# Leaky ReLU of attention logits as one parametric-ReLU activation, with rebuilt engine orders

## What was changed

Each X step's bank is read by one ScalarE activation `Prelu` with slope 0.2, which also frees the bank; VectorE takes the negated maximum of the row from it, and the exponential no longer negates. The cost table of the list schedule gets other numbers, the leans are given by item and layer and by node pair, and the seeded random term is dropped, so all engine orders differ.

```diff
-LEAN = [266837, 6451, 31895, 25523, 12278, 7484, 89381, 11169, 6555]
+LEAN = [[1207982, -128020, 441212], [-273769, -807937, 560275], ...]
+PAIR_LEAN = [-54529, -48423, -81203, -479207, -1242002, 192926, -45503, -75526]
...
-            task("pool", ("xsplit", p), 3156, *deps, ...)
+            task("pool", ("xsplit", p), 2050, *deps, ...)
...
-                task("pe", ("gates_h", g, c, gate), 654, *deps)
+                task("pe", ("gates_h", g, c, gate), 708, *deps)
...
-                task("pe", ("gates_u", g, c, gate), 654, *deps)
+                task("pe", ("gates_u", g, c, gate), 708, *deps)
...
-                task("pool", ("split", g, c), 1764, ...)
+                task("pool", ("split", g, c), 1250, ...)
...
-            spent = {"T": cost(0, 214), "P": 696, "R": cost(54, 55), "X": 707 if layer == 1 else cost(54, 167),
-                     "Y": 427 if layer == 1 else cost(0, 107), "A": 1640 if layer == 1 else cost(0, 427)}[kind]
+            spent = {"T": cost(0, 218), "P": 748 if layer == 1 else 718, "R": cost(184, 55), "X": 862 if layer == 1 else cost(0, 375),
+                     "Y": 436 if layer == 1 else cost(0, 109), "A": 1792 if layer == 1 else cost(0, 432)}[kind]
...
             elif kind == "X" and layer == 1:
                 task("act", part, 478, me("pe"))
-                task("dve", part, 1330, me("act"))
-                drain[b] = of("dve", *part, lag=LAT - 730)
+                task("dve", part, 600, me("act"))
+                drain[b] = me("act")
...
+def leaning(part):
+    what, *arg = part
+    if what == "att":
+        q, j = arg[0], arg[1]
+        return LEAN[q][CONTENT[ITEMS[q][2]][j][0] - 1]
+    if what in ("norm0", "apply0"):
+        return LEAN[arg[0]][0]
+    if what in ("agg", "gates_h", "gates_u", "gru", "split", "turn"):
+        return PAIR_LEAN[SLOTS[arg[0]][0]]
+    return 0
...
-    urgency = {t: level[t] + shake * next(draw) + (LEAN[t[1][1]] if t[1][0] in ("att", "norm0", "apply0") else 0) for t in T}
+    urgency = {t: level[t] + leaning(t[1]) for t in T}
...
-                    act.activation(e, bank[:, 0:w * P], ACT.Copy, scale=-SLOPE).then_inc(scaled_ready[s], 1)
+                    act.activation(e, bank[:, 0:w * P], ACT.Prelu, alpha=SLOPE).then_inc(drained(q, j)[0], 1)
...
-                        last = act.activation(e, e, ACT.Exp, scale=-1.0, bias=mtop[s][u % 2][:, h:h + 1])
+                        last = act.activation(e, e, ACT.Exp, bias=mtop[s][u % 2][:, h:h + 1])
...
-                    dve.wait_ge(scaled_ready[s], nth(q, i, graphs=2, each=2))
-                    dve.scalar_tensor_tensor(e, b, -1.0, e, ALU.mult, ALU.min).then_inc(taken[0], 1)
                     dve.wait_ge(*taken)
-                    dve.tensor_reduce(mtop[s][u % 2][:, 0:w], e, AX.X, ALU.min).then_inc(mtop_ready[s], 1)
+                    dve.tensor_reduce(mtop[s][u % 2][:, 0:w], prob[s][u % 2][:, 0:w, :], AX.X, ALU.max, negate=True).then_inc(mtop_ready[s], 1)
```

More of the change, by code:

```diff
@@ L108 @@
 IDENT_READY = 1600
-SEED, SHAKE = 545, 0
-LEAN = [266837, 6451, 31895, 25523, 12278, 7484, 89381, 11169, 6555]
+LEAN = [[1207982, -128020, 441212], [-273769, -807937, 560275], [-252517, 63374, 185861], [1252819, 46010, 896606], [-79990, 406953, -1262535], [66689, -104268, -803207], [716205, -81997, -1118402], [-80391, 157597, -73392], [394982, -1240428, 79150]]
+PAIR_LEAN = [-54529, -48423, -81203, -479207, -1242002, 192926, -45503, -75526]
 LOADS = (["wT_0", "wih_0", "wih_1", "wih_2", "xT_0", "vectors", "whh_0", "whh_1", "whh_2", "x_0", "adj_0", "xT_1", "x_1", "adj_1", "wT_1", "wT_2", "bias1"]
@@ L185, in tasks @@
         else:
-            task("pool", ("xsplit", p), 3156, *deps, of("pool", "xsplit", p - 1, lag=0) if p > NS else (None, 0))
+            task("pool", ("xsplit", p), 2050, *deps, of("pool", "xsplit", p - 1, lag=0) if p > NS else (None, 0))
         task("dve", ("edges", p), 202, loaded(f"adj_{p}"), *([of("pe", "agg", SLOT[p - NR, LAYERS - 1])] if p >= NR else []),
@@ L205, in tasks @@
             deps += [loaded(f"x_{p}"), of("dve", "edges", p)]
-        task("pe", ("agg", g), 872, *deps)
+        task("pe", ("agg", g), 892, *deps)
         task("act", ("agg", g), 478, of("pe", "agg", g))
@@ L237, in tasks @@
             if it < LAYERS - 1:
-                task("pool", ("split", g, c), 1764, of("dve", "gru", g, c), of("pe", "gates_h", g, KC - 1, GATES - 1),
+                task("pool", ("split", g, c), 1250, of("dve", "gru", g, c), of("pe", "gates_h", g, KC - 1, GATES - 1),
                      *([of("pool", "split", g, 0, lag=0)] * c))
-        task("pe", ("turn", g), 427, *[of("dve", "gru", g, c) for c in range(KC)], *node_free("turn", g))
+        task("pe", ("turn", g), 436, *[of("dve", "gru", g, c) for c in range(KC)], *node_free("turn", g))
         if it < LAYERS - 1:
@@ L251, in tasks @@
         more = POOL_APPLY * (n - 1)
-        task("pool", ("norm0", q), 1122 + more, of("dve", "norm0", q))
+        task("pool", ("norm0", q), 1350 + more, of("dve", "norm0", q))
         task("act", ("apply0", q), 493, of("pool", "norm0", q, lag=LAT - more))
@@ L317, in tasks @@
                 task("act", part, cost(50, 107), me("pe"))
-                task("dve", part, cost(260, 270), me("act"))
-                drain[b] = of("dve", *part, lag=LAT - 60 - n * 200)
+                task("dve", part, cost(70, 135), me("act"))
+                drain[b] = me("act")
                 task("act", name(1), cost(0, 386), me("dve"))
@@ L328, in tasks @@
                 if u == n - 1:
-                    task("pool", part, 1122 + more, me("dve"))
+                    task("pool", part, 1350 + more, me("dve"))
                     task("act", name(1), 493, of("pool", *part, lag=LAT - more))
@@ L334, in tasks @@
                 task("dve", name(2), cost(520, 942), me("act"), att("pool", A1, 1))
-                task("pool", name(2), 1122 + more, me("dve", 2))
+                task("pool", name(2), 1350 + more, me("dve", 2))
                 task("act", name(3), 493, of("pool", *name(2), lag=LAT - more))
@@ L340, in tasks @@
                 last = [of("sp", "store", old, lag=3000)] if old is not None else []
-                task("pool", part, 1122 + more, me("dve"), *last)
+                task("pool", part, 1350 + more, me("dve"), *last)
                 task("act", name(1), 493, of("pool", *part, lag=LAT - more), *last)
@@ L363, in keep_warm, with make_schedule @@
     orders["pe"] = out
[L366 to L373, removed]
+def leaning(part):
[8 more added lines that the diff above has]
+    return 0
+def make_schedule():
     T = tasks()
@@ L387, in make_schedule @@
     assert len(sorted_) == len(T)
-    level, draw = {}, draws(seed)
+    level = {}
     for t in reversed(sorted_):
         level[t] = T[t][0] + max([lag + level[u] for u, lag in followers[t]], default=0)
-    urgency = {t: level[t] + shake * next(draw) + (LEAN[t[1][1]] if t[1][0] in ("att", "norm0", "apply0") else 0) for t in T}
+    urgency = {t: level[t] + leaning(t[1]) for t in T}
     done, free, ready = {}, {e: 0 for e in ENGINES}, {e: {} for e in ENGINES}
@@ L557, in graph_layers @@
             sems(n, KC) for n in ("gates_filled", "h_used", "r_hn_ready", "z_ready", "pre_ready", "n_ready", "d_ready", "e_ready", "h_ready"))
-        att_filled, xT_hi_ready, parts_ready, scaled_ready, mtop_ready, summed, prob_ready = (
-            sems(n, NSTR) for n in ("att_filled", "xT_hi_ready", "parts_ready", "scaled_ready", "mtop_ready", "summed", "prob_ready"))
+        att_filled, xT_hi_ready, parts_ready, mtop_ready, summed, prob_ready = (
+            sems(n, NSTR) for n in ("att_filled", "xT_hi_ready", "parts_ready", "mtop_ready", "summed", "prob_ready"))
         exp_ready, less_ready, y0_ready, normed, stored = (
@@ L1052, in attend @@
                     w = HU if layer == 1 else n
-                    i = u if layer == 1 else 2 * n + layer - 2
                     e = flat(prob[s][u % 2][:, 0:w, :])
-                    act.activation(e, bank[:, 0:w * P], ACT.Copy, scale=-SLOPE).then_inc(scaled_ready[s], 1)
+                    act.activation(e, bank[:, 0:w * P], ACT.Prelu, alpha=SLOPE).then_inc(drained(q, j)[0], 1)
                 if kind == "X" and phase == 1 and layer == 1:
@@ L1065, in attend @@
                         e = prob[s][0][:, k, :]
-                        last = act.activation(e, e, ACT.Exp, scale=-1.0, bias=mtop[s][0][:, k:k + 1], accum_out=zsum[s][:, k:k + 1])
+                        last = act.activation(e, e, ACT.Exp, bias=mtop[s][0][:, k:k + 1], accum_out=zsum[s][:, k:k + 1])
                     last.then_inc(summed[s], 1)
@@ L1251, in attend @@
                     w = HU if layer == 1 else n
-                    i = u if layer == 1 else 2 * n + layer - 2
-                    e = prob[s][u % 2][:, 0:w, :]
-                    b = bank[:, 0:w * P].rearrange("p (a b) -> p a b", a=w)
-                    dve.wait_ge(scaled_ready[s], nth(q, i, graphs=2, each=2))
```

(3 more changed lines are left out.)

## The computation

```python
def gated(x, A):                       # layer 0
    h = x
    for i in range(3):
        aggr = einsum('bst,bsd->btd', A, h @ weight[i])
        h = gru_cell(aggr, h)          # r, z, n gates
    return h
def attention(x, adj):                 # layers 1 to 3, cut to the core
    h = x @ W
    logit = leaky_relu((h @ a1)[:, :, None] + (h @ a2)[:, None, :], 0.2)
    logit = where(adj, logit, -9e15)
    return softmax(logit) @ h          # layer 2: softmax over axis 1, then elu
x = layernorm(x + gated(x)); x = layernorm(x + attention_1(x)); ...   # and 2, 3
```

## Baseline

| | before |
|---|---|
| time, median of 3 (lowest to highest) | 448.18 us (448.06 to 450.45) |
| profiled execution: span of the slowest core | 447.3 us |
| spans of the 8 cores | 444.4 to 447.3 us |
| TensorE busy | 434.0 us (97%), 3414 products |
| VectorE / ScalarE / GpSimd busy | 282.0 / 262.5 / 181.3 us |
| chain of waits, TensorE's share | 83% |

### Its profile

How to read it: one execution, slowest core, us unless ns; L and a number is a source line. 1 busy time by engine, 2 the same in 40 slices (tenths; PEclk the granted TensorE clock), 3 DMA queues, 4 the chain that set the end, 5 groups by cost and what they waited for, 6 DMA issues and landing times.

```text
span 447.3 us, 9148 instructions; the slowest of 8 cores (444.4 to 447.3 us)
## 1 busy us (share of the span) xinstructions
PE 434.0 (97%) x3414; PEld 397.0 (89%) x3414; DVE 282.0 (63%) x696; ACT 262.5 (59%) x664; POOL 181.3 (41%) x425
## 2 busy tenths in 40 slices
PE   7999999999999999999999999999999999999993
PEld 6999999998899899889899999999998878887772
DVE  3694354665675566677744657655347598757874
ACT  2454353435866655655865655555445898777683
POOL 3053333533025464644332453365342204335655
PEclk9999999999999999999999999999999999899998
DMA  7930000210000000310000000000000000000002
GB/s 203 286 114 0 2 1 1 60 60 0 2 1 1 2 0 1 82 61 26 1 1 1 1 1 2 0 25 25 2 1 2 1 0 1 2 0 1 2 17 79
DMA packets 7243, 12.00 MB, mean 27 GB/s; under 512 B 928, under 2 KB 2336, under 8 KB 7200
## 3 DMA queue, kind: packets, MB, share of 16 engines
q1 hardware_dynamic: 7200, 11.42, 8.7%
HBM read 9.32 MB, written 2.10 MB: 26 GB/s over the span
## 4 chain that ended last, share of the span: by engine, by line
PE 83%; DVE 6%; POOL 4%; ACT 3%; DMA 2%; issue 2%; SPq 0%; POOLq 0%; DVEq 0%
PE gates_rz L759 10%; PE gates_rz L761 10%; PE gates_rz L760 10%; PE gates_ih L759 5%; PE gates_ih L761 5%; PE gates_ih L760 5%; PE node_bank L828 4%; PE att_bank L973 4%; PE att_bank L777 4%; PE att_bank L984 3%; PE att_bank L966 3%; PE att_bank L759 2%; PE node_bank L880 2%; PE att_bank L761 2%; PE att_bank L760 2%; PE att_bank L911 2%
## 5 line engine op out<-in xcount | busy, mean ns | idle before, releaser
L689 POOL TENSOR_TENSOR dd<-h_feat,nn 128x256 f32<-128x256 f32 x48 | 36.2, 756 | 101.4 <-ACT nn L1031 101.1
L759 PE MATMUL gates_rz<-h_hi,whh_hi 128*128 128x256 f32 x192 | 57.6, 300 | 0.3 <-DVE whh_lo L1136 0.2
L759 PE MATMUL gates_rz<-u_hi,wc_hi 128*128 128x256 f32 x192 | 57.1, 298 | 0.4 <-DVE u_lo L1184 0.4
L1020 ACT ACTIVATE tr<-gates_rz,half_b 128x256 f32<-128x256 f32 x48 | 22.7, 473 | 53.3 <-PE gates_ih L761 49.1
L761 PE MATMUL gates_rz<-u_hi,wc_lo 128*128 128x256 f32 x192 | 53.9, 281 | 0.0
L761 PE MATMUL gates_rz<-h_hi,whh_lo 128*128 128x256 f32 x192 | 53.8, 280 | 0.0
L760 PE MATMUL gates_rz<-u_lo,wc_hi 128*128 128x256 f32 x192 | 53.8, 280 | 0.0
L760 PE MATMUL gates_rz<-h_lo,whh_hi 128*128 128x256 f32 x192 | 53.8, 280 | 0.0
L1189 DVE SCALAR_TENSOR_TENSOR pre<-tr,hn 128x256 f32<-128x256 f32 x48 | 21.3, 443 | 43.9 <-ACT hn L1021 43.7
L1060 ACT ACTIVATE prob<-prob,mtop 128x128 f32<-128x128 f32 x128 | 40.3, 393 | 7.9 <-DVE mtop L1259 7.8
L759 PEld LDWEIGHTS gates_rz<-h_hi,whh_hi 128*128 128x128 f32 x192 | 36.2, 189 | 1.4 <-issue 0.6
(11 more groups left out here) (231 smaller groups left out, 1344.9 us busy)
## 6 DMA issues: line engine op xcount, KB each, us to landing
h_feat<-in_xT SPq DMA_DIRECT2D x8, 256.0 KB, 5.0
x_in<-in_x SPq DMA_DIRECT2D x8, 256.0 KB, 6.2
out<-result SPq DMA_DIRECT2D x7, 256.0 KB, 2.0
adj_in<-in_adj SPq DMA_DIRECT2D x8, 128.0 KB, 6.2
prob<-in_p SPq DMA_DIRECT2D x3, 256.0 KB, 11.3
y<-in_wT SPq DMA_DIRECT2D x2, 256.0 KB, 6.5
xn<-in_wih SPq DMA_DIRECT2D x2, 256.0 KB, 5.5
y<-in_whh SPq DMA_DIRECT2D x2, 256.0 KB, 8.0
```

Source lines behind the costliest of these rows:

```text
L689: pool.tensor_tensor(dd[c][:], h_feat[r][:, c, :], nn[c][:], ALU.subtract).then_inc(d_ready[c], 1)
L759: pe.matmul(o, w_hi, x_hi, start=start, stop=False, skip_group_check=True)
L1020: act.activation(tr[c][:], bank3(gates_rz[c], 2)[:, 0, :], ACT.Tanh, bias=half_b[:, c:c + 1], scale=0.5)
```

## Expected

The prediction took TensorE's own work to bound the kernel until about 390 us, then the latency of the few remaining streams' steps. It summed 448.2 - 1.5 (removed passes) - 4.5 (filler time) = 442 us, range 434.5 to 448.5 us.

## On the chip

The edit cost 2.4% of the run time.

The changed kernel takes 460.36 us in the median (459.20 to 461.58, 5 runs); before it took 448.88 us in the same comparison (448.06 to 450.87). The ratio is 1.0236, with a 95% interval of 1.0207 to 1.0265: slower.

What follows compares the result with a forecast made beforehand.

Steps and rivals of the forecast that it cites:

- TensorE's own work binds the kernel until about 390 us: Until about 390 us: TensorE's queue stays filled, 117 ns a product from 300 to 325 us; removing a VectorE pass gains nothing.
- The parametric ReLU costs what the copy cost: ScalarE's pass over the bank in each logit step: the same cost as the copy's 525 ns was expected.
- Two to four removed passes on the end's path: Late logit steps on the path setting the end: 0.3 to 0.6 us saved per pass, about 1.5 us together.
- The order will pull attention work forward and part of the filler time will disappear: Between 392 and 438 us: late items start earlier; 40 per cent of 10.3 us filler gained, put at 4.5 us.
- The strongest way to a slower time: At the end: rebuilt order's fixed queues stall, leaving a longer one-item chain, about 455 us; any slower result had chance 0.11.

## Looking back

### Why the prediction was wrong

The main cause: the rebuilt schedule plans 32 filler products (products of an identity, put into gaps of TensorE's queue) instead of 57, or 25 instead of 50 behind those at the start, and late in the kernel TensorE's granted clock falls from 2.4 to 1.2 GHz for long on most cores (from about 394 to 411 us on five of eight in the profiled execution). In the changed kernel's runs, 17 of 32 cores have a mean clock between 0.96 and 0.975 and take 457.8 us in the median; the 8 cores with 0.994 or more take 448.2 us. That difference, 9.6 us, is the clock's, as all cores run one program. The slowest of eight cores sets the time, and in every run some cores fell. Two runs show that fillers decide it. Sixteen more late fillers in the changed kernel brought it from 460.36 to 455.05 us (from 1.0236 to 1.0093 of the kernel before), with 19 of 24 cores at a clock of 0.994 or more. Taking the 50 late fillers out of the kernel before, with nothing else changed, brought it to 461.61 us, against 450.25.

Cores with a mean clock of 0.994 or more took 448.2 us after and 445.4 before. These 2.8 us are at most the new order's own, so by subtraction about 9 of the 11.5 us lost are the clock's (an estimate). They are not all the order's: in the profiled execution of the changed kernel the three cores at 0.994 also fell to half speed for a short stretch between 377 and 383 us. Before, the 24 cores with a mean clock of 0.989 to 0.993 took 447.2 us in the median, so one such short fall may be worth 1.8 us, which would leave 1 us to the order (an estimate). Which of the new costs and leans makes that was not tried.

Point by point:

- *TensorE's own work binds the kernel until about 390 us, so a VectorE pass removed there shortens nothing.* That held for the order of before. With the activation alone in the old order the kernel took 450.04 us against 450.25, a ratio of 0.9998 (0.9978 to 1.0018), though VectorE lost a pass in each of its 50 logit steps (592 ns each in the 42 on the attention banks). In the rebuilt order, which was planned without that pass, it does not hold: with the pass put back there, TensorE stopped directly behind it for 5.1 us before 390 us.
- *The parametric ReLU costs what the copy cost.* That held: 522 ns against 525. One table load of 1283 ns stands in both traces, so no switch was added. The Trainium skill's page "ScalarE activation tables: per-element evaluation and per-set limits", section "What a function is on this engine", says that the table read does not change an instruction's cost for the same operands; the trace agrees with these two numbers.
- *Two to four removed passes on the end's path are worth about 1.5 us.* Too large for the old order: the run with the activation alone gave 0.2 us, inside its interval. Inside the rebuilt order, which is planned for the shorter step, they are worth far more. With the old step put back there the kernel took 480.84 us, 20 us above the changed kernel, with 6.8 us of direct waits of TensorE behind the pass put back.
- *The order will pull attention work forward and part of the filler time will disappear; of 10.3 us, 40 per cent is gained: 4.5 us.* (40 per cent of 10.3 is 4.1 us, a small slip.) This step failed, and not because the order did something else. Attention was pulled forward: the last products of the node part's gates began at 367.0 us instead of 353.1. Late filler time fell from 10.3 to 6.3 us, 39 per cent. But filler time was not lost time. It held the clock, a cost that the prediction put at nothing, and removing it cost about 10 us on the cores that fell, instead of giving 4.5. (The 60 fillers that the prediction counted were also 30 products, each with two records.)
- *The strongest way to a slower time is a longer chain of one item alone at the end, 455 us.* The direction came true by another mechanism, and the size, 460.36 us, was not reached by this one either. The cores with a clock of 0.994 or more ended at 447.2 to 450.0 us with the same chain.

The wrong step could have been doubted from the profile before. Its slowest core stood at a mean granted clock of 0.992, and the clock of the slice from 380 to 391 us reads 8 (0.88):

```profile
PEclk9999999999999999999999999999999999899998
```

From 380 to 392 us this core has 4 filler records, 0.6 us, where the 20 us before have 24 and the 46 us behind have 60. The clock had given way where fillers were few, and that was the place to ask what they do. It is a hint and no more: the other seven cores of that execution held their clock there.

The Trainium skill's page "TensorE: Matmul & The Clock Gate", Part 1, says that a clock gate passes either all of the clock's pulses or half of them. The trace agrees on the two levels: read by single microseconds from 388 to 432 us, the slowest core of the changed kernel shows 1.00 or 0.50 in 40 of 44, and the four values between (0.59, 0.87, 0.54, 0.55) stand where the clock changes. Busy time in the records gave no warning: ahead of the fall, from 380 to 392 us, TensorE was busy for 11.75 of 12 us.

### What to carry to other kernels

Before you count filler products as time to be won, ask what the granted clock is without them; take them out once and measure, as the 11.4 us here show. A schedule rebuilt with truer durations can see fewer gaps and plan fewer fillers, here 32 instead of 57, so the number of fillers in the late stretch must be compared between the kernels beside the order itself. Where cores with one program differ in span, sort them by granted clock first: it shows what the clock costs within one program (9.6 us here) without another run. Then look at the cores with a high mean clock stretch by stretch, since they too may have fallen for a short time.

### What the hardware showed that was not expected

TensorE's clock fell to 1.2 GHz with hardly a gap in its work: 11.75 of 12 us busy ahead of the fall, and 10.00 of 10 us at half speed from 400 to 410 us. The same program fell at different times and for different lengths on the cores of one execution, though they had done nearly the same number of products by 392 us (3031 and 3023 records on cores 1 and 2). Five cores stood at half speed from about 394 to 411 us, three of them again from about 418 to 424, and took 455.0 to 458.6 us. The other three fell for a few us between 377 and 383 us, not after, and took 448.1 to 450.0 us. Why a core takes the one course or the other is open. With sixteen more small products 19 of 24 cores had a clock of 0.994 or more, and such cores took 450.4 us instead of 448.2, a price of about 2.2 us, though the 448.2 us include the short fall.
